# First group norm's statistics on VectorE from the residual in token order, which is loaded first

**Profile.** The page is one execution under the profiler, slowest core; times in us unless marked ns, Lnnn a source line. Parts: engine busy times, 40 slices in busy tenths (PEclk is TensorE's granted clock), DMA queues, the critical chain, the costliest instruction groups (busy, mean ns, idle before and its releaser), DMA issues. The chain is left out here.

```text
span 1170.2 us, 21411 instructions
## 1 busy us (share of the span) xinstructions
PE 957.2 (82%) x6680; PEld 754.0 (64%) x6682; DVE 790.0 (68%) x1958; ACT 632.7 (54%) x1465; POOL 293.6 (25%) x301
## 2 busy tenths in 40 slices
PE   3499999874563979999951799999989677999998
PEld 3377887753452978788740567666666455777775
DVE  3465766686566834444338787878878755888987
ACT  0044443343433044444435786868768566888885
POOL 1498300133100767777743400000000000000000
PEclk8899999977576579999985799999999778999999
DMA  9704200000002011111133100000000006444340
GB/s 384 285 13 146 73 0 1 1 1 0 1 1 72 1 39 52 52 52 49 52 98 76 75 2 1 0 0 0 0 0 0 1 9 140 91 115 110 90 81 19
DMA packets 33853, 63.84 MB, mean 55 GB/s; under 512 B 4450, under 2 KB 18162, under 8 KB 32264
## 3 DMA queue, kind: packets, MB, share of 16 engines
q1 hardware_dynamic: 29192, 53.74, 15.4%
q0 software_dynamic: 4608, 9.45, 2.8%
HBM read 54.13 MB, written 9.04 MB: 54 GB/s over the span
## 5 line engine op out<-in xcount | busy, mean ns | idle before, releaser
L2008 DVE TENSOR_REDUCE f_neg_max<-psum 128x1 f32<-128x128 f32 (+7 forms) x128 | 95.6, 752 | 17.1 <-PE psum L1936 15.5
L1710 ACT ACTIVATE e_hid<-psum,f_b 128x512 f32<-128x512 f32 x128 | 87.7, 691 | 33.0 <-PE psum L90 30.9
L999 PE MATMUL psum<-ident,y 128*128 128x128 f32 x128 | 33.2, 410 | 84.9 <-ACT y L959 84.2
L2064 ACT ACTIVATE f_prob<-psum,f_neg_max 128x128 f32<-128x128 f32 (+7 forms) x128 | 95.2, 745 | 12.6 <-DVE f_neg_max L2008 11.0
L1950 PE MATMUL psum<-ident,f_prob 128*128 128x128 f32 x576 | 91.6, 287 | 10.8 <-ACT f_prob L2064 9.0
L1778 DVE TENSOR_TENSOR e_weighted<-e_hid,e_gate_all 128x512 f32<-128x512 f32 x128 | 87.6, 685 | 11.0 <-DMA e_gate_all<-gate_rows 11.0
L1510 DVE TENSOR_TENSOR e_hid<-e_gate,psum 128x342 f32<-128x342 f32 x72 | 36.8, 512 | 81.2 <-ACT e_gate L1464 77.0
L999 PEld LDWEIGHTS psum<-ident,y 128*128 128x128 f32 x128 | 21.7, 206 | 96.4 <-ACT y L959 95.8
L1469 ACT COPY e_hidT<-psum 128x128 f32<-128x128 f32 (+1 forms) x216 | 42.7, 270 | 67.7 <-PE psum L1412 67.7
L1371 POOL DMA_INDIRECT y_rows<-e_y_out,e_scatter_to x72 | 71.2, 989 | 29.8 <-issue 19.8
L1367 POOL DMA_INDIRECT e_x_in<-x_rows,e_gather_from x72 | 70.0, 972 | 26.9 <-issue 26.9
(11 more groups left out here) (396 smaller groups left out, 2684.6 us busy)
## 6 DMA issues: line engine op xcount, KB each, us to landing
e_gate_all<-gate_rows SPq DMA_DIRECT2D x16, 1024.0 KB, 11.2
conv_xs<-in_x_rows SPq DMA_DIRECT2D x8, 1152.0 KB, 20.1
conv_taps<-in_taps SPq DMA_DIRECT2D x8, 512.0 KB, 20.6
b_stage<-in_w SPq DMA_DIRECT2D x4, 684.0 KB, 4.1
conv_x<-in_x_conv SPq DMA_DIRECT2D x1, 2048.0 KB, 16.8
resid<-in_x_tok SPq DMA_DIRECT2D x1, 2048.0 KB, 17.6
x_rows<-y SPq DMA_DIRECT2D x1, 2048.0 KB, 8.7
e_xT_hi<-y_rows SPq DMA_DIRECT2D x4, 512.0 KB, 6.9
```

The costliest lines, as they stand in the source:

```text
L999: mm = t.transpose(ps[:, m, b * P:b * P + P], xh[:, m * B + b], k.ident[:])
L1710: s.activation(hid[n % HID][:], ps[:, n % 4], ACT.Gelu, bias=k.f1_b[:, n:n + 1]).then_inc(hid_taken, 1)
L2008: v.tensor_reduce(neg_max[:, n:n + 1], sc(n), AX.X, ALU.max, negate=True).then_inc(max_ready, 1)
L2064: s.activation(prob[n % 4][:, 0:(n // HEADS + 1) * P], sc(n), ACT.Exp, bias=neg_max[:, n:n + 1], accum_out=total[:, n:n + 1]).then_inc(pro ...
```

**Old kernel.**

| what | value |
|---|---|
| time, median of 3 runs | 1172.7 us (1170.06 to 1173.03) |
| profiled execution | 1171.95 us |
| its span | 1170.2 us |
| busy shares PE, PEld, DVE, ACT, POOL | 82%, 64%, 68%, 54%, 25% |
| DMA engines' rate, 10 to 20, 20 to 30, 30 to 40 us | 425, 418, 411 GB/s |
| TensorE's granted clock, same stretches | 0.99, 0.50, 1.00 |
| last border sum of VectorE (L274) starts | 10.67 us |
| `x_conv` in use by VectorE from | 21.87 us |
| issue of the residual's load (L217), and its landing | 31.20 us, 17.6 us later |
| first transpose of the next stage (L528) starts | 44.57 us |

**Task.**

```python
def _gn(v, G=32, eps=1e-05):
    B_, H_, W_, C_ = v.shape
    g = v.reshape(B_, H_, W_, G, C_ // G)
    m = jnp.mean(g, axis=(1, 2, 4), keepdims=True)
    s = jnp.var(g, axis=(1, 2, 4), keepdims=True)
    return ((g - m) / jnp.sqrt(s + eps)).reshape(v.shape)

x = x + _L0_conv_ref(_gn(x), ...)     # 7x7 depthwise convolution, ReLU, scale and shift, attention
x = x + _L1_conv_ref(_gn(x), ...)
...                                   # four more residual blocks
```

**Patch.** The copy `x_conv` is gone. The residual is loaded ahead of everything else. VectorE takes, for each image, a partition's mean for each group (a sum and a product), the differences from it, their squares, and the sum of those. TensorE averages the means over all partitions; VectorE spreads a group's mean to its 4 channels (`wide`), and four matmuls of one column each, one for each image, turn that to the channels' partitions. The same is done with the variances. The root and the reciprocal are then taken of four numbers in a partition.

```diff
--- before.py
+++ after.py
@@ -168,14 +168,12 @@
     nc, a, ps = k.nc, k.a, k.psum
     CHUNKS = 8
     EACH = 32 // CHUNKS
-    STATS_AT = 2
     xs = k.sb("conv_xs", [P, 32, 4, PITCH], ctx=ctx)
     taps = k.sb("conv_taps", [P, 32, 4, 2, 32], ctx=ctx)
-    xc = k.sb("conv_x", [P, B, 32, H], ctx=ctx)
-    parts, mv = k.sb("conv_parts", [P, 32, 6], ctx=ctx), k.sb("conv_mv", [P, 32, 2], ctx=ctx)
-    apart, spread, mean, root, inv, masked, masked_inv = (
-        k.sb("conv_" + n, [P, 32], ctx=ctx) for n in ("apart", "spread", "mean", "root", "inv", "masked", "masked_inv"))
-    own4, own_group = k.sb("conv_own4", [P, 4, 8], ctx=ctx), k.sb("conv_own_group", [P, 8], ctx=ctx)
+
+    own, squares, apart = (k.sb("conv_" + n, [P, B, 32], ctx=ctx) for n in ("own", "squares", "apart"))
+    moved = [k.sb(f"conv_moved{i}", [P, 32, M, 4], ctx=ctx) for i in range(2)]
+    wide, root = k.sb("conv_wide", [P, B, 32, 4], ctx=ctx), k.sb("conv_root", [P, B], ctx=ctx)
     dw, by_w = k.sb("conv_dw", [P, TAPS, TAPS], ctx=ctx), k.sb("conv_by_w", [P, TAPS, TAPS], ctx=ctx)
     by_hw, by_h = k.sb("conv_by_hw", [P, TAPS, TAPS], ctx=ctx), k.sb("conv_by_h", [P, TAPS, W], ctx=ctx)
     bn, bn_s = k.bn, k.bn_s
@@ -184,18 +182,18 @@
         k.conv_sems.append(ctx.enter_context(nc.semaphore(name)))
         return k.conv_sems[-1]
 
-    x_loaded, bn_loaded, dw_loaded = sem("a_x_loaded"), sem("a_bn_loaded"), sem("a_dw_loaded")
+    bn_loaded, dw_loaded = sem("a_bn_loaded"), sem("a_dw_loaded")
     chunk_loaded = [sem(f"a_chunk_loaded{i}") for i in range(CHUNKS)]
-    zeroed, consts, own_made = sem("a_zeroed"), sem("a_consts"), sem("a_own_made")
-    counted, agreed, averaged, chain = sem("a_counted"), sem("a_agreed"), sem("a_averaged"), sem("a_chain")
+    zeroed, consts = sem("a_zeroed"), sem("a_consts")
+    counted, averaged, chain = sem("a_counted"), sem("a_averaged"), sem("a_chain")
     rooted, inverted, bn_ready, reach = sem("a_rooted"), sem("a_inverted"), sem("a_bn_ready"), sem("a_reach")
     k.resid_loaded = sem("resid_loaded")
     EPS = 1e-5
 
 
-    EACH_PART = 4 * H
-    x_groups = xc[:].rearrange("p b (g c) h -> p (b g) (c h)", c=4)
-    MEAN, VAR = ps[:, 7, 0:32], ps[:, 7, 32:64]
+    groups = k.resid[:].rearrange("p m b (g c) -> p b g m c", c=4)
+
+    MEAN, MEAN_OF, VAR_OF = ps[:, 7, 0:P], ps[:, 7, P:P + B], ps[:, 7, 2 * P:2 * P + B]
 
 
     inside = [slice(3, 7), slice(2, 7), slice(1, 7), slice(0, 7), slice(0, 6), slice(0, 5), slice(0, 4)]
@@ -203,6 +201,7 @@
     with nc.Block() as block:
         @block.sync
         def _(sp):
+            sp.dma_start(k.resid[:], a["x_tok"]).then_inc(k.resid_loaded, 16)
             for i in range(CHUNKS):
                 some = slice(i * EACH, i * EACH + EACH)
                 sp.dma_start(xs[:, some], a["x_rows4"][:, some]).then_inc(chunk_loaded[i], 16)
@@ -210,28 +209,18 @@
                 if i == 0:
                     sp.dma_start(dw[:], a["dw"]).then_inc(dw_loaded, 16)
                     sp.dma_start(bn, a["bn"]).then_inc(bn_loaded, 16)
-                if i == STATS_AT:
-                    sp.dma_start(xc[:], a["x_conv"]).then_inc(x_loaded, 16)
             for dst, src in k.attn_pairs:
                 sp.dma_start(dst, src).then_inc(k.attn_loaded, 16)
-            sp.dma_start(k.resid[:], a["x_tok"]).then_inc(k.resid_loaded, 16)
 
         @block.gpsimd
         def _(pool):
             g = nc.gpsimd
             g.memset(k.group_mean[:], 0.0).then_inc(zeroed, 1)
-            g.memset(own4[:], 1.0).then_inc(zeroed, 1)
-            pool.wait_ge(zeroed, 2)
+            pool.wait_ge(zeroed, 1)
             for r in range(4):
                 g.memset(k.group_mean[32 * r:32 * r + 32, 32 * r:32 * r + 32], 1.0 / 4096).then_inc(zeroed, 1)
 
-            pool.wait_ge(zeroed, 6)
-            g.affine_select(own4[:], own4[:], [[-32, 4], [-4, 8]], ALU.is_ge, 0.0, base=0,
-                            channel_multiplier=1).then_inc(own_made, 1)
-            pool.wait_ge(own_made, 1)
-            g.affine_select(own4[:], own4[:], [[32, 4], [4, 8]], ALU.is_ge, 0.0, base=3,
-                            channel_multiplier=-1).then_inc(own_made, 1)
-
+            pool.wait_ge(zeroed, 5)
             g.memset(k.all_mean[:], 1.0 / P).then_inc(consts, 1)
             g.memset(k.ident[:], 0.0).then_inc(consts, 1)
             g.memset(k.identb[:], 0.0).then_inc(consts, 1)
@@ -270,36 +259,36 @@
             v.tensor_copy(k.reach[:, 0:3], by_h[:, 0:3]).then_inc(reach, 1)
             v.tensor_copy(k.reach[:, 3:H - 3], by_h[:, 3:4].to_broadcast([P, H - 6, W])).then_inc(reach, 1)
             v.tensor_copy(k.reach[:, H - 3:H], by_h[:, 4:7]).then_inc(reach, 1)
-            dve.wait_ge(own_made, 2)
-            v.tensor_reduce(own_group[:], own4[:].rearrange("p r g -> p g r"), AX.X, ALU.max).then_inc(reach, 1)
-
-            dve.wait_ge(x_loaded, 16)
-            for q in range(32):
-                v.bn_stats(parts[:, q], x_groups[:, q]).then_inc(counted, 1)
-            for q in range(32):
-                dve.wait_ge(counted, q + 1)
-                v.bn_aggr(mv[:, q], parts[:, q]).then_inc(agreed, 1)
-
+
+            dve.wait_ge(k.resid_loaded, 16)
+            for b in range(B):
+                at, own_b = moved[b % 2][:], own[:, b]
+                v.tensor_reduce(own_b, groups[:, b], AX.XY, ALU.add).then_inc(counted, 1)
+                dve.wait_ge(counted, 5 * b + 1)
+                v.tensor_scalar(own_b, own_b, 1.0 / 32, None, ALU.mult).then_inc(counted, 1)
+                dve.wait_ge(counted, 5 * b + 2)
+                v.tensor_tensor(at, groups[:, b], own_b.unsqueeze(2).unsqueeze(3).to_broadcast([P, 32, M, 4]),
+                                ALU.subtract).then_inc(counted, 1)
+                dve.wait_ge(counted, 5 * b + 3)
+                v.tensor_tensor(at, at, at, ALU.mult).then_inc(counted, 1)
+                dve.wait_ge(counted, 5 * b + 4)
+                v.tensor_reduce(squares[:, b], at, AX.XY, ALU.add).then_inc(counted, 1)
+
+
+            by_group = MEAN.rearrange("p (b g) -> p b g", b=B)
             dve.wait_ge(averaged, 1)
-            v.scalar_tensor_tensor(apart[:], MEAN, -float(EACH_PART), mv[:, :, 0], ALU.mult, ALU.add).then_inc(chain, 1)
-            v.tensor_scalar(mean[:], MEAN, -float(EACH_PART), None, ALU.mult).then_inc(chain, 1)
+            v.tensor_tensor(apart[:], own[:], by_group, ALU.subtract).then_inc(chain, 1)
+            v.tensor_copy(wide[:], by_group.unsqueeze(3).to_broadcast([P, B, 32, 4])).then_inc(chain, 1)
             dve.wait_ge(chain, 1)
             v.tensor_tensor(apart[:], apart[:], apart[:], ALU.mult).then_inc(chain, 1)
             dve.wait_ge(chain, 3)
-            v.tensor_tensor(spread[:], apart[:], mv[:, :, 1], ALU.add).then_inc(chain, 1)
-
-            mine = own_group[:].unsqueeze(1).to_broadcast([P, B, 8])
-            by_b = lambda t: t[:].rearrange("p (b g) -> p b g", b=B)
-            dve.wait_ge(reach, 21)
-            v.tensor_tensor(by_b(masked), by_b(mean), mine, ALU.mult).then_inc(chain, 1)
+            v.scalar_tensor_tensor(apart[:], squares[:], 1.0 / 32, apart[:], ALU.mult, ALU.add).then_inc(chain, 1)
+            dve.wait_ge(averaged, 2)
+            v.tensor_scalar(k.neg_mean, MEAN_OF, -1.0, None, ALU.mult).then_inc(chain, 1)
             dve.wait_ge(chain, 5)
-            v.tensor_reduce(k.neg_mean, by_b(masked), AX.X, ALU.add).then_inc(chain, 1)
+            v.tensor_copy(wide[:], apart[:].unsqueeze(3).to_broadcast([P, B, 32, 4])).then_inc(chain, 1)
             dve.wait_ge(rooted, 1)
-            v.reciprocal(inv[:], root[:]).then_inc(inverted, 1)
-            dve.wait_ge(inverted, 1)
-            v.tensor_tensor(by_b(masked_inv), by_b(inv), mine, ALU.mult).then_inc(inverted, 1)
-            dve.wait_ge(inverted, 2)
-            v.tensor_reduce(k.inv_std, by_b(masked_inv), AX.X, ALU.add).then_inc(inverted, 1)
+            v.reciprocal(k.inv_std, root[:]).then_inc(inverted, 1)
 
             dve.wait_ge(rooted, 2)
             v.reciprocal(bn_s[:, 1:2], bn_s[:, 0:1]).then_inc(bn_ready, 1)
@@ -313,8 +302,8 @@
         @block.scalar
         def _(act):
             s = nc.scalar
-            act.wait_ge(averaged, 2)
-            s.activation(root[:], VAR, ACT.Sqrt, bias=EPS, scale=float(EACH_PART)).then_inc(rooted, 1)
+            act.wait_ge(averaged, 3)
+            s.activation(root[:], VAR_OF, ACT.Sqrt, bias=EPS).then_inc(rooted, 1)
             act.wait_ge(bn_loaded, 16)
             s.activation(bn_s[:, 0:1], bn[:, 3:4], ACT.Sqrt, bias=EPS).then_inc(rooted, 1)
 
@@ -324,11 +313,15 @@
 
             def average():
 
-                pe.wait_ge(zeroed, 6)
-                pe.wait_ge(agreed, 32)
-                t.matmul(MEAN, k.group_mean[:], mv[:, :, 0], start=True, stop=True).then_inc(averaged, 1)
-                pe.wait_ge(chain, 4)
-                t.matmul(VAR, k.group_mean[:], spread[:], start=True, stop=True).then_inc(averaged, 1)
+                pe.wait_ge(consts, 1)
+                pe.wait_ge(counted, 5 * B)
```

(8 more changed lines are left out.)

**Forecast.** The prediction took the kernel as bound by its loads up to 42 us; 3.1 us for the later last chunk and 0.4 for the clock summed to +3.5 us, giving 1176.2 us, range 1172.5 to 1180.0.

**Effect.** Run time stayed within half a per cent, up by 0.46%.

| | before | after |
|---|---|---|
| time, median of 8 runs | 1170.28 us (1169.33 to 1173.03) | 1175.89 us (1172.96 to 1179.02) |
| ratio | | 1.0046, interval 1.0029 to 1.0062 |
| profiled execution, its span | 1171.95 us, 1170.2 us | 1175.82 us, 1174.0 us |
| residual landed, from its issue | 17.6 us | 7.9 us |
| chunk 6 starts | 38.09 us | 38.95 us |

The kernel is slower by 0.46%, some 5.4 us (the two medians lie 5.6 us apart). The timeline of the kernel after shows where; its columns are start us, us, engine, line, operation, [idle before]. The rows at 38.95, 40.83 and 46.73 us answer to those of before at 38.09, 39.98 and 42.30 us, and the first one to that at 7.63 us.

The account below looks back on a forecast made before the run.

Parts of the forecast that it names:

- The early load moves only the early chunks, and the last one still lands in time: Loads of the first convolution: early chunks shift by about 5 us and have slack; the last still lands at about 42.2 us.
- VectorE's 20 us of statistics stay hidden: VectorE during the first convolution: statistics start near 16 us, end at 36 to 37 us, before TensorE finishes chunk 6 (40.0 us).
- The chain takes 5.4 us where it took about 1.8, and holds back the last chunk by 3.1 us: Between chunks 6 and 7: mean, copies, small matmuls and root take 5.4 us; chunk 7 starts at 45.4 us, 3.1 us later.
- A little of the clock may go as well: 0.4 more: TensorE's granted clock: a little of its lead may go, as it once fell to 0.50 within 4 us of idleness; 0.4 us.
- The way to no slowdown, a chain of 3.2 us: Between chunks 6 and 7: one-column matmuls and copies take half the forecast time, the chain fits in 3.2 us; time 1173.6 us.

**Why the prediction was right.**

The change cost 0.46%, about 5.4 us: 1170.28 us before and 1175.89 us after, medians of 8 runs. The main cause is the chain of small dependent steps that TensorE runs between the second last chunk of the convolution and the last, and must finish before the last chunk: mean, spread copy, four matmuls of one column, spread copy, four more, root. From the mean's matmul to the last chunk it is now 5.90 us; it was 2.32, of which the chain took some 1.8 and a wait for the last chunk's data the rest. TensorE's clock fell to half within the longer chain, so that the last chunk took 3.64 us instead of 1.96. With that chain's mean and both of its spread copies moved under the chunk before it, and everything else of the change kept, the kernel took 1170.76 us, a ratio of 0.9999 to the kernel before (0.9986 to 1.0013). With the spreading left out, which gives the norm the wrong channels' numbers, it took 1171.79 us, ratio 1.0004.

The forecast was slower, 1176.2 us, and 1175.89 us was measured. That these agree within 0.3 us is luck: the forecast added 3.5 us, which was too little, to 1172.7 us, the median of three runs, which was too high; the median of eight is 1170.28 us and the loss 5.4 us. It was also nearly undecided on the direction, with chances of 0.48 for slower by over 0.3% and 0.46 for within 0.3%. What it had right is the mechanism, a longer chain ahead of the last chunk. Point by point:

- *The early load moves only the early chunks, and the last one still lands in time.* Right. With only the order of the loads changed (the other copy sent first, nothing else) the second last chunk started at 38.23 us instead of 38.09, and the kernel took 1171.61 us, ratio 1.0003. In the kernel after it started at 38.95 and, in another execution, at 38.66 us, and the last chunk waited for the root and not for its data. The start near 39 us is usual with the residual loaded first: of six traces of kernels that do so, five have it at 38.66 to 38.96 us and one at 38.09. So the shift of up to 0.9 us may be a small cost of the new loads which the forecast left out. In the time it doesn't show: two of the kernels that have it ran at ratios of 0.9999 and 1.0004.
- *VectorE's 20 us of statistics stay hidden.* Right, and to the time: forecast to end at 36 to 37 us, ended at 36.62 us; the kernel without the spreading kept them and was 0.04% above the time before (interval of the ratio 0.9990 to 1.0018).
- *The chain takes 5.4 us where it took about 1.8, and holds back the last chunk by 3.1 us.* Nearly right in the chain: 5.90 us, of which 0.81 us is the clock, so that the chain without it, 5.09 us, was put a little too long; at full clock its parts are 0.53 us for the mean, 1.47 for the first VectorE steps, 1.09 for each of the two groups of small matmuls with its hand-over (the second took 1.90, less those 0.81), 0.68 for the second spread, 0.23 for the root. The last chunk came 4.4 us later, at 46.73 instead of 42.30 us: the chain itself also began 0.85 us later. With the spreading left out it is 2.17 us, and the loss was gone (1171.79 us).
- *A little of the clock may go as well: 0.4 more.* This is the term that was mis-sized. In the trace it measured 2.5 us: 0.81 in the second group of small matmuls (1.86 against 1.05 us) and 1.68 in the last chunk. A second execution of the same kernel showed the same, 1.87 and 3.64 us. The forecast knew that the clock had once fallen in a pause, and did not ask what would run right behind a chain in which TensorE stands idle for 2.5 of 5.9 us: 64 matmul operations that everything waits for. With the pauses filled with repeated matmuls the last chunk took 1.96 us and the kernel 1174.10 us, 0.21% above before instead of 0.46%; the intervals overlap (1.0008 to 1.0034 and 1.0029 to 1.0062). In that trace the clock had fallen before the chain (0.50 from 40 to 42 us) and rose within it, so it isn't shown that the filling kept the clock up.
- *The way to no slowdown, a chain of 3.2 us,* didn't come by itself: four matmuls of one column took 1.05 us, little less than the 1.2 us of the forecast. What brought the time back, with the matmuls as they are, was moving work under the chunk before.

The matmuls of one column have the price of their weights, not of their column: in the kernels with both groups in one row, 16 operations (two for each matmul written) take 1.95 us and their weight loads 1.86 us, 116 ns each. At half clock eight such loads took 1.78 us, 222 ns each (second group of the kernel after). The Trainium skill, page "TensorE: Matmul & The Clock Gate", section "LDWEIGHTS (loading the stationary operand)", gives the nanoseconds of a weight load as its number of columns divided by 1.2; an estimate from it is 107 ns for 128 columns. The trace agrees within a tenth at full clock; at half clock the measured load is about twice as long.

The clock of the kernel after was 1.00 from 32 to 44 us, then 0.51 and 0.50 until the last chunk was through. It fell in the chain, where TensorE had been busy for 1.05 us of the two from 42 to 44 us, and it was back at 1.00 in the window from 52 us, after the last chunk had kept TensorE busy for 3.64 us. The Trainium skill, page "TensorE: Matmul & The Clock Gate", section "What's actually happening", describes the half clock as the default state, a throttle that activity releases, with the same two levels. The trace agrees, in that the clock fell in a stretch with pauses and rose behind one without.

What stays open: which stretch the lower clock takes differs between kernels (it fell on the chunks before the chain in four of those tried, and in the chain in both traces of the kernel after), and one trace doesn't give its mean cost. So the division of the 5.4 us into chain and clock isn't shown by any run's time. The times of the kernel after spread over 6 us, and they go with the mean granted clock of the whole execution: 0.901 in the fastest of the eight (1172.96 us), 0.887 in the slowest (1179.02 us). Two executions whose next stage began within 0.3 us of each other (50.69 and 50.41 us) took 1175.82 and 1172.48 us, so much of this spread arises behind this stage; where, isn't shown.

**What to carry to other kernels.**

Statistics that end before the loads do cost nothing measurable (here 20 us of them, with the ratio at 1.0004 once the chain was short); what costs is the short chain that turns them into a scale, at the one place where the matmul engine has to wait for it. Count that chain in hand-overs, and start it one tile of work earlier than its result is needed: here the mean's matmul went before the second last chunk instead of after it, each spread copy got a buffer of its own, and the time was that of before (ratio 0.9999). And price what runs right behind the chain at half clock as well: here that is 3.64 us instead of 1.96.

**What the runs showed of the hardware.**

- Repeating 64 operations of finished matmuls in the pauses of the chain did not make the kernel slower, and likely faster: the ratio went from 1.0046 (1.0029 to 1.0062) to 1.0021 (1.0008 to 1.0034).
- A second wait ahead of ScalarE's first function moved its table load of 1.28 us from the start of the kernel (0.79 us) into the chain (42.96 us), and from the negated mean to the root it took 1.54 us instead of 0.20. With the two waits folded into one, the load was back at the start (0.79 us), and the whole kernel went from 1172.80 to 1170.76 us, ratios 1.0018 and 0.9999. Not all of this need be the load: in the trace with it, the last chunk also met the half clock (3.29 us). The Trainium skill, page "ScalarE: Activation LUTs", section "What ACT_TABLE_LOAD costs", gives 1,283 ns for the load, and 1,380 ns more for a drain at every switch to a different set of functions. The trace agrees on the load, 1,283 ns. It has no room for the drain in this first load of the kernel, since all that was added comes to 1.34 us.
- A spread copy of 512 elements took VectorE 0.68 us from PSUM and 0.43 us from SBUF (the first and the second spread of the kernel after).
